# The prologue on TensorE: five dummy products, the modulation's small products in four groups, lane 1's transposes ahead of the gate rows

## The diff under test

Five dummy products stand in place of three. All four score tiles of lane 0 (g_sim) come before any of the modulation's second part. That part, 16 small products in one piece before, is split into four groups of four, mod_cols(1) to mod_cols(4), and one group stands behind the transposes of each tile of lane 0's probabilities (g_pT_tile). Lane 1's transposes (g_turn(1)) then come before the gates, and half of lane 0's attn*v products stands on either side of the gate rows. The gate rows of both lanes take banks 4 and 5 in turn, so lane 1's wait for ScalarE to have read lane 0's. VectorE's mod_gates waits for the last of the groups, and the other engines' lists follow the new order.

```diff
@@ -56,7 +56,7 @@
     W2_STEPS = 3
-    WARM = 3
+    WARM = 5
 
...
...
@@ -330,6 +330,8 @@
             p["q_rot"] = lambda o, t: (p["q_rot_q"](o, t), p["q_rot_k"](o, t))
+            if "g_pT" not in own:
+                p["g_pT"] = lambda g: [p["g_pT_tile"](g, t) for t in range(T)]
             return p
...
@@ -343,15 +345,15 @@
             p["g_ln"](1)
             p["g_proj"](0)
             p["w_split"]()
-            p["g_sim"](0, 0, 3)
-            p["mod_cols"](1)
-            p["g_sim"](0, 3, T)
+            p["g_sim"](0, 0, T)
+            for t in range(T):
+                p["g_pT_tile"](0, t)
+                p["mod_cols"](1 + t)
+            p["g_turn"](1)
             p["mod_gates"]()
-            p["g_pT"](0)
+            p["g_pv"](0, 0)
             p["mod_rows"]()
-            p["g_turn"](1)
-            for half in range(2):
-                p["g_pv"](0, half)
+            p["g_pv"](0, 1)
             for half in range(2):
                 p["g_out"](0, half)
             p["g_res"](0)
@@ -636,11 +638,12 @@
                     pe.wait_ge(silu_ready, 1)
-                else:
+                elif k == 1:
                     pe.wait_ge(wmod_loaded, 16)
                     pe.wait_ge(cols_read, 1)
-                cols = range(2 * C) if k == 0 else range(2 * C, 6 * C)
-                for j, col in enumerate(cols):
+                cols = range(2 * C) if k == 0 else range((k + 1) * C, (k + 2) * C)
+                for col in cols:
+                    j = col if k == 0 else col - 2 * C
                     for c in range(C):
...
@@ -653,17 +656,19 @@
                     for j in range(2):
+                        if l:
+                            pe.wait_ge(rows_read, j + 1)
                         for k in range(2 * C):
                             col = (2 + 2 * j) * C + k
-                            last = pe.transpose(ps[3 + 2 * l + j][:, chunk(k)], mod_col[:, col, l:l + 1].broadcast_to([P, P]), ident[:])
+                            last = pe.transpose(ps[4 + j][:, chunk(k)], mod_col[:, col, l:l + 1].broadcast_to([P, P]), ident[:])
                         last.then_inc(rows_filled, 1)
...
                 if g:
-                    pe.wait_ge(cols_read, 2)
-                    pe.wait_ge(rows_read, 2 * LANES)
+                    pe.wait_ge(attn_read, 1)
+                    pe.wait_ge(fold_read, 1)
                 for c in range(C):
...
@@ -675,6 +680,8 @@
                     pe.wait_ge(attn_read, 2)
+                else:
+                    pe.wait_ge(cols_read, 2)
                 for n, (m, ec) in enumerate(((0, 0), (0, 1), (1, 0), (1, 1))):
...
@@ -705,16 +712,15 @@
 
-            def g_pT(g):
-
-                for t in range(T):
-                    if t < 3:
-                        pe.wait_ge(g_exp, nth_g(g, 4, t + 2))
-                    else:
-                        pe.wait_ge(g_pT_ready, nth_g(g, 4, 1))
-                    for k in range(T):
-                        last = pe.transpose(g_bank(g, G_PT + t)[:, tile(k)], g_P[g][:, t, tile(k)], ident[:])
-                    last.then_inc(g_pT_filled, 1)
+            def g_pT_tile(g, t):
+
+                if t < 3:
+                    pe.wait_ge(g_exp, nth_g(g, 4, t + 2))
+                else:
+                    pe.wait_ge(g_pT_ready, nth_g(g, 4, 1))
+                for k in range(T):
+                    last = pe.transpose(g_bank(g, G_PT + t)[:, tile(k)], g_P[g][:, t, tile(k)], ident[:])
+                last.then_inc(g_pT_filled, 1)
 
...
...
@@ -994,7 +1000,7 @@
                         act.wait_ge(rows_filled, 2 * l + j + 1)
-                        act.activation(mod_bc[l][:, 2 * j:2 * j + 2, :].rearrange("p r d -> p (r d)"), ps[3 + 2 * l + j][:], ACT.Copy).then_inc(rows_read, 1)
+                        act.activation(mod_bc[l][:, 2 * j:2 * j + 2, :].rearrange("p r d -> p (r d)"), ps[4 + j][:], ACT.Copy).then_inc(rows_read, 1)
 
...
@@ -1009,18 +1015,17 @@
 
-            def g_pT(g):
-
-                for t in range(T):
-                    act.wait_ge(g_pT_filled, nth_g(g, 4, t + 1))
-                    act.activation(g_PT[g][:, :, tile(t)], g_bank(g, G_PT + t)[:].rearrange("p (k q) -> p k q", k=T), ACT.Copy).then_inc(g_pT_ready, 1)
+            def g_pT_tile(g, t):
+
+                act.wait_ge(g_pT_filled, nth_g(g, 4, t + 1))
+                act.activation(g_PT[g][:, :, tile(t)], g_bank(g, G_PT + t)[:].rearrange("p (k q) -> p k q", k=T), ACT.Copy).then_inc(g_pT_ready, 1)
 
...
 
-            first_G(pieces(w_turn=w_turn, w_out_turn=w_out_turn, w_fold=w_fold, mod_rows=mod_rows, w_split=w_split, g_proj=g_proj, g_sim=g_sim, g_pT=g_pT))
+            first_G(pieces(w_turn=w_turn, w_out_turn=w_out_turn, w_fold=w_fold, mod_rows=mod_rows, w_split=w_split, g_proj=g_proj, g_sim=g_sim, g_pT_tile=g_pT_tile))
 
...
...
@@ -1191,7 +1196,7 @@
 
-                dve.wait_ge(cols_filled, 2)
+                dve.wait_ge(cols_filled, 1 + T)
                 dve.tensor_copy(mod_part[:, 2:6], ps[7][:, 0:4 * C * B].rearrange("p (r n) -> p r n", r=4)).then_inc(cols_read, 1)
...
```

More of the change, by code:

```diff
@@ L321, in chunk @@
             return slice(c * P, (c + 1) * P)
-        PIECES = ("w_turn w_out_turn w_fold mod_cols mod_gates mod_rows w_split g_ln g_turn g_proj g_sim g_pT g_pv g_out g_res g_stats g_norm "
+        PIECES = ("g_pT_tile w_turn w_out_turn w_fold mod_cols mod_gates mod_rows w_split g_ln g_turn g_proj g_sim g_pT g_pv g_out g_res g_stats g_norm "
                   "q_load q_proj_q q_proj_k q_proj_v q_rot_q q_rot_k q_fin q_turn f_wo f_stats f_norm f_turn f_w1 f_w2 f_w2_product last_stats last_oT last_w2 lane_out S").split()
@@ L734, in g_pv_tile @@
                     last.then_inc(g_out_filled, 1)
-            first_G(pieces(w_turn=w_turn, w_out_turn=w_out_turn, w_fold=w_fold, mod_cols=mod_cols, mod_rows=mod_rows, g_turn=g_turn, g_proj=g_proj, g_sim=g_sim, g_pT=g_pT, g_pv=g_pv))
+            first_G(pieces(w_turn=w_turn, w_out_turn=w_out_turn, w_fold=w_fold, mod_cols=mod_cols, mod_rows=mod_rows, g_turn=g_turn, g_proj=g_proj, g_sim=g_sim, g_pT_tile=g_pT_tile, g_pv=g_pv))
             def q_load(o):
@@ L963, in f_w2 @@
                     last.then_inc(w2_filled, 1)
-            main_part(pieces(g_proj=g_proj, g_sim=g_sim, g_pT=g_pT, g_pv=g_pv, q_load=q_load,
+            main_part(pieces(g_proj=g_proj, g_sim=g_sim, g_pT_tile=g_pT_tile, g_pv=g_pv, q_load=q_load,
                              q_proj_q=q_proj_q, q_proj_k=q_proj_k, q_proj_v=q_proj_v, q_turn=q_turn, S=S, f_wo=f_wo, f_turn=f_turn, f_w1=f_w1, f_w2_product=f_w2))
@@ L1168, in f_w1 @@
                         act.activation(gel(o, k)[0:REST, tokens], bank[rows], ACT.Gelu, bias=b1_col[rows, layer, 2 * HC:2 * HC + 1]).then_inc(gelu_ready, 1)
-            main_part(pieces(g_proj=g_proj, g_sim=g_sim, g_pT=g_pT, q_load=q_load, q_proj_k=q_proj_k, q_proj_v=q_proj_v, q_turn=q_turn, S=S,
+            main_part(pieces(g_proj=g_proj, g_sim=g_sim, g_pT_tile=g_pT_tile, q_load=q_load, q_proj_k=q_proj_k, q_proj_v=q_proj_v, q_turn=q_turn, S=S,
                              last_oT=last_oT, f_norm=f_norm, f_turn=f_turn, f_w1=f_w1))
```

## What the kernel has to compute

```python
def reference(x, w_q, b_q, w_k, b_k, w_v, b_v, w_out, b_out, wqkv, q_scale, k_scale, wo, ln_g, ln_b, w1, b1, w2, b2, c, wmod):
    mod = (silu(c) @ wmod).reshape(16, 6, 1, 256)              # c: 16 x 256, wmod: 256 x 1536
    sa, ca, ga, sb, cb, gb = (mod[:, i] for i in range(6))
    ga = (2 * (ga >= 0) - 1) * maximum(abs(ga), 0.25)
    gb = (2 * (gb >= 0) - 1) * maximum(abs(gb), 0.25)
    h = layernorm(x) * (1 + ca) + sa                           # x: 16 x 512 x 256
    x = x + ga * attn(h)     # one head of 256: softmax(q k^T / 16) v, times w_out, plus b_out
    h = layernorm(x) * (1 + cb) + sb
    x = x + gb * ffn(h)      # two layers, each: 8 heads of 64, local attention over windows of 128 tokens
    return x                 # with l2-normalised, rotated q and k; then a gated MLP (GELU); residuals
```

## Baseline

| | before |
|---|---|
| median of 3 runs | 448.42 us (447.83 to 448.8) |
| the profiled execution's own time | 447.66 us |
| its span, slowest core (all cores) | 445.8 us (443.3 to 445.8 us) |
| busy, PE / DVE / ACT / POOL | 417.2 / 294.0 / 222.7 / 173.1 us |
| share of the chain that ended last | PE 64%, DVE 17%, DMA 8%, ACT 6%, issue 4% |
| mean granted TensorE clock of the cores | 0.906 to 0.913 |

### One profiled run, no edit

One profiled execution on the slowest core, in us unless ns is written; L12 is line 12 of the kernel. 1 busy time (PEld: TensorE's weight loads), 2 busy tenths in 40 slices (PEclk: granted clock), 3 DMA queues, 4 the chain that ended last, 5 costly groups with the idle time before them and its releaser, 6 DMA issues.

```text
span 445.8 us, 6970 instructions; the slowest of 8 cores (443.3 to 445.8 us)
## 1 busy us (share of the span) xinstructions
PE 417.2 (94%) x2424; PEld 321.5 (72%) x2424; DVE 294.0 (66%) x877; ACT 222.7 (50%) x538; POOL 173.1 (39%) x190
## 2 busy tenths in 40 slices
PE   5999999999959999999999979999998998998896
PEld 2856666588736988777688857777986775786885
DVE  3324244765998667876994697769677777854444
ACT  1252403263479624637884264489625439754230
POOL 1002502656810578840430495634045740000290
PEclk8687688888868888899999989999999999999999
DMA  6845202000010003100040200000500000000011
GB/s 186 246 117 128 97 1 87 8 1 1 1 48 1 8 13 105 43 1 0 2 125 16 57 2 1 0 1 1 165 14 6 1 1 1 2 6 13 7 49 47
DMA packets 22195, 17.96 MB, mean 40 GB/s; under 512 B 9932, under 2 KB 20112, under 8 KB 22160
## 3 DMA queue, kind: packets, MB, share of 16 engines
q1 hardware_dynamic: 22160, 17.52, 13.4%
HBM read 14.37 MB, written 2.10 MB: 37 GB/s over the span
## 4 chain that ended last, share of the span: by engine, by line
PE 64%; DVE 17%; DMA 8%; ACT 6%; issue 4%; SPq 0%; DVEq 0%; POOL 0%; ACTq 0%
PE bank L939 9%; PE bank L766 9%; PE bank L961 7%; DMA half_shift<-f 6%; PE bank L829 4%; PE bank L845 4%; PE bank L898 4%; PE bank L705 4%; PE bank L813 4%; PE bank L732 4%; PE bank L682 4%; DVE share_a L1391 3%; ACT share_a L1078 2%; PE bank L690 2%; PE bank L645 2%
## 5 line engine op out<-in xcount | busy, mean ns | idle before, releaser
L766 PE MATMUL bank<-wqkv_sb,hTq 128*128 128x512 f32 x288 | 78.3, 426 | 0.0
L939 PE MATMUL bank<-hTf,w_sb 128*128 128x512 f32 (+1 forms) x330 | 68.0, 358 | 3.3 <-DVE kT_area L1509 1.7
L1078 ACT ACTIVATE share_a<-share_a,lowest 128x256 f32<-128x256 f32 (+1 forms) x128 | 60.2, 473 | 16.5 <-DVE lowest L1391 16.4
L766 PEld LDWEIGHTS bank<-wqkv_sb,hTq 128*128 128x128 f32 x288 | 57.7, 205 | 13.8 <-issue 1.5
L939 PEld LDWEIGHTS bank<-hTf,w_sb 128*128 128x128 f32 x330 | 53.3, 191 | 14.9 <-DVE hTf L1335 2.6
L1391 DVE CUSTOM_DVE_ANT_0 share_a<-bank,mask 128x256 f32<-128x256 f32 (+1 forms) x128 | 44.2, 385 | 11.9 <-PE bank L813 11.6
L1655 POOL TENSOR_TENSOR rn<-ss,minus_half 128x16 f32<-128x16 f32 x16 | 46.9, 2931 | 1.3
L829 PE MATMUL bank<-ident,share_a 128*128 128x128 f32 x224 | 38.1, 294 | 8.1 <-ACT share_b L1088 7.3
L1404 DVE TENSOR_SCALAR share_a<-share_a,rs 128x256 f32<-128x256 f32 (+1 forms) x128 | 43.2, 379 | 2.3
L1541 POOL TENSOR_TENSOR rstd<-mv,eps_t 128x2 f32<-128x2 f32 (+1 forms) x12 | 2.4, 197 | 103.2 <-DVEq L1484 70.3
L829 PEld LDWEIGHTS bank<-ident,share_a 128*128 128x128 f32 x224 | 25.7, 146 | 22.2 <-issue 11.8
(11 more groups left out here) (170 smaller groups left out, 774.5 us busy)
## 6 DMA issues: line engine op xcount, KB each, us to landing
w_st<-in_L_ffn_wqkv_dram SPq DMA_DIRECT2D x2, 1536.0 KB, 11.8
w_st<-in_L_ffn_w_dram SPq DMA_DIRECT2D x4, 640.0 KB, 6.9
w_sb<-in_L_ffn_w_dram SPq DMA_DIRECT2D x2, 640.0 KB
x<-in_L_attn_x_dram SPq DMA_DIRECT2D x2, 512.0 KB, 7.2
share_a<-in_L_wmod_dram SPq DMA_DIRECT2D x1, 1024.0 KB, 12.9
x_spill<-x SPq DMA_DIRECT2D x2, 512.0 KB, 3.1
attn_wT<-in_L_ffn_wo_dram SPq DMA_DIRECT2D x2, 512.0 KB, 5.2
w_st<-x_spill SPq DMA_DIRECT2D x2, 512.0 KB, 8.1
```

The lines of the kernel that those rows point to most:

```text
L766: last = pe.matmul(ps[j][:], hTq[:, a, c, tile(t)], wqkv_sb[:, b, c, j * INNER:(j + 1) * INNER], start=(n == 0), stop=(n == len(TERMS) - 1))
L939: last = pe.matmul(w1_bank(o, k)[:, 0:width], w1_sb[:, b, q, at:at + P], hTf[:, a, q, tokens], start=(n == 0), stop=(n == len(TERMS) - 1))
L1078: act.activation(keys, keys, ACT.Exp, bias=lowest[:, k:k + 1], scale=-1.0, accum_out=sums[:, k:k + 1]).then_inc(exp_ready, 1)
```

## Expected

TensorE was taken to bound the prologue and the work behind it. The order's 1.8 us (at most 3.1, less 1.2 to 1.5 for low clock) and the dummies' 0.6 gave 448.4 - 2.4 = 446.0 us, range 443.6 to 448.0.

## On the chip

Faster: a run takes 3.2% less time than it did.

The kernel after took 445.08 us in the median of six executions (431.86 to 446.43), the kernel before 448.20 us in the same comparison (447.15 to 448.98). The ratio is 0.9675, with a 95% interval of 0.9593 to 0.9757. Only two of the six executions after (431.86 and 434.70 us) had every core at a mean clock of 0.97 to 0.99; the other four had one or two pairs of neighbouring cores at 0.91 to 0.92 and took 444.73 to 446.43 us, and the ratio sets those two against all six of the kernel before, whose profiled execution had every core at 0.91.

A forecast was written before the change was run, and what follows sets the result against it.

The forecast's parts named there:

- the level of 0.81: Granted clock at which the prologue's small matmuls, last score tile and 32 transposes were priced: 11.0 us instead of 14.1.
- a lead of 2.4 us: Gain in the prologue, 1.8 us from the order and 0.6 from the dummies, expected to reach the kernel's end.
- at most 3.1 us: Ceiling on the new order's gain between the small products and the last gate rows read, were 0.81 held throughout.
- kept 1.8: Order's gain left from 3.1 us after a clock fall of some 3 to 4 us takes back 1.2 to 1.5.
- the mixed stretch: Prologue part mixing transposes with small products; transposes fill only about 35% (2.3 of 6.5 us), so clock may fall.
- the way to a slower end: Clock stays at 0.50 through mixture, lane 1's transposes and attn*v products, some 10 us; ends near 449.5 us; slower 0.06.
- the row maximum and the exponential covered: In the prologue, both were to hide behind small products and attn*v products, part of the at most 3.1 us.
- Two more were to give 0.6 us: Two extra dummies shorten idle time before 9.52 us; first eight transposes lose about 0.7 of 1.97 us; 0.6 us counted.
- the small matmuls behind the first transposes: Early prologue: they wait for their weights and let the clock fall again, so their 3.43 us shrink little.

## Looking back

### Why the forecast of the direction held and its size did not

**The main cause of the measured ratio is a state of the chip and not the change.** In some executions a pair of neighbouring cores is granted a clock of 0.81 for some 160 us; this is called the 0.81 stretch. The ratio of 0.9675 sets executions of the new kernel in which no core had it (431.86 and 434.70 us) against executions of the old one at 447.15 to 448.98 us, whose profiled one had it on all eight cores, from 21 to 25 us until 184 to 187 us. A plain copy of the old kernel, without any edit, took 434.69 to 437.17 us in six of 13 executions and 447.20 us or more in the other seven. Compared in executions without the stretch, nine of the new and ten of the old in one comparison, the medians are 435.01 and 436.60 us, the ratio 0.9957 (0.9933 to 0.9981). So of the 14.9 us between 448.20 us and the mean of those two executions, 433.28 us, 11.6 us (448.20 to 436.60, the latter from the later comparison) are the stretch. The rest, 3.3 us there and 1.6 us where it was measured more often, is the kernel.

**The step that failed.** The prediction took the level of 0.81 as given, in the kernel before and after, and let a lead of 2.4 us run through to the end: 446.0 us, with 443.6 to 448.0. The new kernel's four executions with the stretch took 444.73 to 446.43 us, median 445.87, against 448.20 us, 2.3 us less. That the median of all six, 445.08 us, lies near 446.0 too is luck: it hangs on how many of the six had the stretch, and in a later comparison, where four of 13 had it, the same kernel's median was 435.15 us. What it didn't see is that the level comes and goes from execution to execution, which the trace of the kernel before couldn't show, since all its cores had it. Each core pays 12.7 us for it: taking the medians of the eight cores, 1.6 us between the first product of g_proj(0) and the first score product (11.9 against 10.3), 3.1 us from there to the first product of g_proj(1) (29.8 against 26.7), and 8.0 us behind it (382.9 against 374.9). These are the old kernel with the stretch and its copy without.

**What brings the stretch stays open.** Neither half of the change decides it. Five dummies with the old order were free of it in four of six executions, the new order with three dummies in five of eight, seven dummies with the new order in none of four. It starts and ends together on two neighbouring cores, for instance on cores 0 and 1 at 19.2 and 19.5 us while cores 2 to 5 never had it. The Trainium skill, page "TensorE: Matmul & The Clock Gate", Part 1, tells of a peak-current limiter that takes a whole die to 13/16 of the clock once three of its cores run dense matmuls, and holds it while the load lasts. The level agrees (0.81), the reach and the end do not: here one pair of a die was at 0.91 in the mean while the other pair of that die was at 0.97 to 0.98 with the same work, and the level was given back after about 160 us with the matmuls going on. What decides whether a pair goes there is not shown. The same odds throughout hardly explain it: in the first two comparisons none of the 17 executions of the kernel before was below 446.61 us, while nine of the 14 with half of the change, timed beside eleven of them, were below 439; in the two later ones 20 of its 33 were free of the stretch. That the kernel or its place in a comparison shifts the odds is therefore not ruled out; that the unchanged kernel goes both ways is shown.

**The order's gain was about the size that was forecast, but at full clock.** The prediction gave it at most 3.1 us and kept 1.8, expecting the clock to fall for 3 to 4 us inside the mixed stretch. From the first score product of lane 0 to the first product of g_proj(1) the median core needs 26.7 us in the old order and 23.3 to 24.5 us in three profiled executions with the new one. At the level that the prediction assumed, only two cores with the new order were profiled from the first score product on (with seven dummies): 29.1 us, with a fall of 6.8 us. The eight cores of the old order needed 29.2 to 30.3 us, the four of them with a fall as long 30.1 to 30.3. So of the 1.8 us about 1 is seen there.

**What low clock costs, and how often it came.** All this is between the same two products. With the new order the clock fell in or behind the mixture on 12 of 32 profiled cores: five times for 3.4 us, six times for 6.8 us, once for 17.1 us; on the other 20 it stayed up. In the old order it fell on all 24. Where TensorE was idle for 0.75 us only, the new order needs 22.8 to 23.0 us without a fall, 24.5 us with one of 3.4 us and 26.1 us with one of 6.8 us: here the low clock cost half of the time that it lasted. The 17.1 us are the way to a slower end that the prediction had priced at 10 us of low clock instead of 6.8 and given a chance of 6%: with seven dummies, one core waited 3.46 us for a late exponential, its clock fell, and the mixture of transposes and small matmuls ran through at 0.50, so that it needed 33.7 us from its first score product to the first product of g_proj(1). It happened on one core of 32.

**Splitting the small matmuls into groups isn't shown to pay.** With all 32 in one piece behind the score tiles the clock fell on all eight cores, for 3.4 us each, and the kernel took 433.44 us in the median, no more than the 435.01 us with the groups. What both new orders have in common is that the score tile no longer stands behind the small matmuls at the low clock (1.98 us instead of 3.64), that nothing waits for ScalarE ahead of lane 1's transposes, and that the copies run beside products. That these give the gain is argued and not shown; they were not told apart.

**Not all waits were hidden.** The prediction saw the row maximum and the exponential covered. With the score tiles together, the last one waits for the first exponential, which stands behind VectorE's split of the weights (3.26 us from 31.38 us on); TensorE stood idle for 0.5 us ahead of 36.30 us. On other cores it was up to 1.7 us in the new kernel, and 3.46 us on the core told of above.

**The dummies were undersized.** Two more were to give 0.6 us. Over the 32 profiled cores with five dummies g_proj(0) starts at 19.4 us in the median, over the 24 with three at 20.5 us: 1.1 us. The prediction was right that the small matmuls behind the first transposes let the clock fall, but it came later, at 11 to 14 us instead of 8 to 13, so a part of them runs at full clock, and from the first small matmul to the next transposes it is 2.2 us instead of 3.4. On two cores of the kernel after the clock didn't fall there at all, and their spans are 425.0 and 425.2 us.

**Why the slowest core gets half.** In the comparison of nine executions with ten, all without the stretch, the median core went from 432.9 to 429.6 us, 3.3 us, more than the 2.4 predicted. The slowest core of an execution went only from 434.8 to 433.2 us (medians), and the fastest from 431.0 to 426.1. The spread grew, and the traces say why in part: whether and for how long a core's clock falls in the prologue differs. In one execution of the new kernel the core with two falls of 6.8 us, at 11.5 and at 42.2 us, had a span of 432.4 us, and one with a single fall of 3.4 us, at 13.6 us, 427.9 us. The time is that of the slowest of eight.

### What to carry to other kernels

Before a per cent or more is put down to an edit on all eight cores, look at the granted clock of every core in every execution, and time an unchanged copy of the old kernel as if it were a new one: here the copy alone moved by 11 us. When an edit's effect shows with either half of it, or ahead of where the half acts, doubt that it is the edit's. The 32 small matmuls in one piece were followed by a fall of the clock on all 32 profiled cores, ahead of the last score tile and behind it; split up between transposes, by one on 12 of 32, once for 17.1 us. The work that ran at 0.50 took 1.9 times as long, the score tile (3.78 us for 1.98) no more so than eight small matmuls (1.50 for 0.79). So count how long the low clock lasts and on how many cores, for the slowest of eight sets the time.

### What the runs showed of the hardware

A granted clock of 0.81 came on a pair of neighbouring cores for about 160 us (158.9 to 162.7 us on the 14 profiled cores that had it, the falls to 0.50 within it included), starting between 19 and 48 us, and cost a core about 12 us of 433. It ended with TensorE busy. One and the same kernel had it on 27 of 184 pairs (15%) in two comparisons and on 20 of 44 in an earlier one. In some executions a pair was at a mean clock of 0.80 to 0.84, with times up to 476.94 us; none of these was profiled. With TensorE busy throughout, 32 matmuls of two columns each in one piece (3.65 us) were followed by a fall of the granted clock from 1.00 to 0.50 on all eight cores. With TensorE idle for 3.46 us and then busy with transposes and such matmuls, the clock was at 0.50 for 17.1 us.
